# A gated delta-rule kernel: gates in two halves, most of the weight split moved into the loop, two comparisons moved to VectorE

## The edit

The gate values are computed in two halves of four sequences (`take`, `softplus`, `sums` and `exps` with h = 0, 1); some of their steps go to ScalarE. The split x lies in seven places, four of them in `yacc`, and is stored from ScalarE's queue. In `gates` only one and a half heads of W and W_out are split; the rest of both is split per item in the loop, in pieces of 96 and 32 columns, 12 items ahead. The norm weight, which scaled W_out before, now scales the transposed output in `x_copy` and `x_low`. The tokens for the residual are loaded into `yacc` in the loop. `store_split` no longer waits for its store. `ff_below` 1 and 2 run on VectorE, with new places in `ORDER`.

```diff
-AHEAD = 2
+LEAD = 12
+OP = H // B
 # gates, sync
-                load_w(f)                       # 16 pieces of W, each stored by store_w
-            for dst, src in loads[FIRST:]:      # cw, W_out, x_tok
-                sp.dma_start(dst, src).then_inc(more_in.sem, 16)
-            for i in range(WOUTS):
-                sp.wait_ge(wout_low.sem, i + 1)
-                sp.dma_start(wout_dram.rearrange("k p w h n -> p k w h n")[:, i * NK // WOUTS:(i + 1) * NK // WOUTS],
+            sp.dma_start(wraw[0][:, 0:HEADW].rearrange("p (k n) -> p k n", k=KT), w_columns(io, slice(0, 1), WCOL)).then_inc(wraw_in[0].sem, 16)
+            sp.dma_start(wraw[0][:, HEADW:].rearrange("p (h n) -> p h n", h=R), wout[0]).then_inc(wraw_in[0].sem, 16)
+            sp.dma_start(wraw[1][:, 0:PARTW].rearrange("p (k n) -> p k n", k=KT), w_columns(io, slice(2, 3), WCOL // 2)).then_inc(wraw_in[1].sem, 16)
...
+            for b in (0, 1, 2, 7):
+                sp.wait_ge(x_stored[b].sem, 16)
 # gates, scalar: the order of its steps
+            for b in range(4):
+                high(b)
+            store(0)
+            high(4)
+            exps(0)
+            for b in (5, 6, 7):
+                high(b)
+            square(0)
+            for b in range(1, 3):
+                store(b)
+            weights(0)
+            exps(1)
+            by_head(0)
+            square(1)
+            weights(1)
+            rows_copy(0)
+            store(7)
+            factors(0)
+            by_head(1)
+            for b in range(3, 7):
+                store(b)
+            rows_copy(1)
+            factors(1)
 # gates, vector
+            def softplus(h):
+                full = (slice(None),) * 4
+                ve.wait_ge(exp_abs.sem, h + 1)
+                link(nc.vector.tensor_scalar(s[full], half(e, h), 2.0, None, ALU.add))
+                link(nc.vector.reciprocal(s[full], s[full]))
...
+            take(0)
+            softplus(0)
+            take(1)
+            sums(0)
+            softplus(1)
+            sums(1)
-            nc.vector.tensor_scalar(wout[:, :, :], wout[:, :, :], nwt[:, 0:1], None, ALU.mult).then_inc(wout_ready.sem, 1)
 # gates, gpsimd
+            for i in range(2):
+                n = HEADW if i == 0 else PARTW
+                pool.wait_ge(ws_high.sem, 2 * i + 2)
+                nc.gpsimd.tensor_tensor(ws[i][:, 1, :], wraw[i][:, 0:n], ws[i][:, 0, :], ALU.subtract).then_inc(ws_low.sem, 1)
+                nc.gpsimd.tensor_tensor(os[i][:, 1, :], wraw[i][:, n:], os[i][:, 0, :], ALU.subtract).then_inc(ws_low.sem, 1)
 # delta_rule, sync
             def load_x(a, p, _):
+                if isinstance(a, int) and a == 2:
+                    for i in range(4):
+                        sp.wait_ge(x_stored[3 + i].sem, 16)
+                        n = slice(i * NB // 4, (i + 1) * NB // 4)
+                        sp.dma_start(yacc[:, n, :], io["x_tok"].rearrange("(n p) h -> p n h", p=128)[:, n, :]).then_inc(y_in.sem, 16)
             def load_raw(a, p, _):
-                sp.dma_start(wraw[:, :, :], w_columns(io, ds((a + AHEAD * B) % ITS, 1))).then_inc(wraw_in.sem, 16)
+                sp.dma_start(wraw[:, :, 0:WP], w_columns(io, ds(f, 1), WP)).then_inc(wraw_in.sem, 16)
+                sp.dma_start(wraw[:, :, WP:], io["W_out"].rearrange("(k h p) n -> k p h n", h=R, p=128)[ds(f // B, 1), :, :, ds((f % B) * OP, OP)]
+                             .rearrange("a p h n -> p (a h) n")).then_inc(wraw_in.sem, 16)
             def store_split(a, p, _):
-                sp.wait_ge(ws_out.sem, ws_out.at(a, 16))
+                sp.dma_start(wout_dram[ds(f // B, 1), :, :, :, ds((f % B) * OP, OP)].rearrange("a p q h n -> p (a q h) n"),
+                             ws[:, :, :, WP:].bitcast(f32).rearrange("p q k n -> p (q k) n")).then_inc(ws_out.sem, 16)
 # delta_rule, the drain: in ORDER ff_below 1 moves behind residual 2, ff_tern 1 behind residual 3, ff_below 2 and ff_tern 2 behind out 3
+            def ff_below(a, p, q):                  # on VectorE
+                if not ends(a) or q == 0:
+                    return
+                ve.wait_ge(ff_halved.sem, q + 1)
+                ve.wait_ge(ff_tern.sem, q)
+                nc.vector.tensor_scalar(below, FF_RAW[q], fhalf[:, 1, q:q + 1], None, ALU.is_lt).then_inc(ff_less.sem, 1)
```

More of the change, by code:

```diff
@@ L74, in build @@
             m["rowv"] = sa("rowv", [128, ITS, NU])
-            m["rows_dram"] = nc.dram_tensor("rows_scratch", (ITS, NC, R, C), f32, kind="Internal").ap()
+            m["wb"] = sa("wb", [128, 2, KT * WCOL], f32r)
+            m["nwt"] = sa("nwt", [128, 1])
+            m["x_stored"] = [Signal(nc, attention, f"x_stored{b}", 16) for b in range(B)]
+            m["rows_dram"] = nc.dram_tensor("rows_scratch", (ITS, NU, C), f32, kind="Internal").ap()
             m["rk_dram"] = nc.dram_tensor("rk_scratch", (1, NC * C), f32, kind="Internal").ap()
@@ L99, in signal @@
             return Signal(nc, ctx, name, per)
-        wout = sb("wout", [128, NV, H])
-        WOUTS, WH = 8, NV // 8
-        wparts = [sb(f"wparts{i}", [128, NK // WOUTS, 2, R, H], f32r) for i in range(2)]
+        HB = NB // 2
         wba = sb("wba", [128, KT, 2 * NV])
         xb = [m["home"][:, p, :].rearrange("p (k s) -> p k s", k=KT) for p in range(2)]
[L105 to L108, removed]
+        own = [sb(f"gxs{p}", [128, 2 * KT * S], f32r) for p in range(3)]
+        parked = yacc[:, :, :].rearrange("p n h -> p (n h)").bitcast(f32r)
+        SIZE = 2 * KT * S
+        places = [own[0][:, :], own[1][:, :], own[2][:, :]] + [parked[:, i * SIZE:(i + 1) * SIZE] for i in range(4)] + [own[0][:, :]]
+        xs = [t.rearrange("p (q k s) -> p q k s", q=2, k=KT) for t in places]
+        REST = LEAD - B
+        HEADW, PARTW = KT * WCOL, KT * REST * WP
+        wraw = [sb("gwraw0", [128, HEADW + R * H]), sb("gwraw1", [128, PARTW + R * REST * OP])]
+        ws1 = sb("gws1", [128, 2, PARTW], f32r)
+        os = [sb("gos0", [128, 2, R * H], f32r), sb("gos1", [128, 2, R * REST * OP], f32r)]
+        ws = [wb[:, :, :], ws1[:, :, :]]
         na = sb("na", [128, NV])
@@ L124, in gates @@
         rows = m["home"][:, 2, :].rearrange("p (b c) -> p b c", b=B)
-        pz = ctx.enter_context(nc.psum_tensor("pz", [128, 512], f32))
-        pg = [ctx.enter_context(nc.psum_tensor(f"pg{i}", [128, 512], f32)) for i in range(4)]
+        gt = [sb(f"ggt{h}", [128, B // 2, NK, NC, R]) for h in range(2)]
+        pz = [ctx.enter_context(nc.psum_tensor(f"pz{i}", [128, 512], f32)) for i in range(4)]
         pt = [ctx.enter_context(nc.psum_tensor(f"pt{i}", [128, 512], f32)) for i in range(2)]
@@ L131, in gates @@
         xs_high, xs_low, ws_high, ws_low = (signal(f"g_{n}") for n in ("xs_high", "xs_low", "ws_high", "ws_low"))
-        xs_out, wraw_in, ws_out = ([signal(f"g_{n}{p}", 16) for p in range(2)] for n in ("xs_out", "wraw_in", "ws_out"))
+        wraw_in, w_out = ([signal(f"g_{n}{i}", 16) for i in range(2)] for n in ("wraw_in", "w_out"))
         made_ones = signal("g_ones")
-        ba_mm, ba_out, x_ready, abs_ready, exp_a, exp_abs = (signal(f"g_{n}") for n in ("ba_mm", "ba_out", "x", "abs", "expa", "expabs"))
+        ba_mm, x_ready, abs_ready, exp_a, exp_abs, relu_ready, s_ready, s2_ready, p_done = (
+            signal(f"g_{n}") for n in ("ba_mm", "x", "abs", "expa", "expabs", "relu", "s", "s2", "p_done"))
         graw_ready, cum_mm, cum_out, dl_ready = (signal(f"g_{n}") for n in ("graw", "cum_mm", "cum_out", "dl"))
[L136 to L139, removed]
+        gt_ready, turn_mm, turn_out, chain = signal("g_gt"), signal("g_turn_mm"), signal("g_turn_out"), signal("g_chain")
+        rows_out = signal("g_rows_out", 16)
         block = ctx.enter_context(nc.Block())
@@ L144, in gates @@
             (na[:, :], io["A_log"].rearrange("(a n) -> a n", a=1).broadcast_to([128, NV])),
-            (nwt[:, :], io["norm_weight"].rearrange("(p a) -> p a", a=1)),
+        ]
+        more = [
             (triu[:, :], io["triu"]),
@@ L148, in gates, with half @@
             (cw[:, :, :], io["convw"]),
-            (wout[:, :, :], io["W_out"].rearrange("(h p) n -> p h n", p=128)),
-            (yacc[:, 0:NB // 2, :], io["x_tok"].rearrange("(n p) h -> p n h", p=128)[:, 0:NB // 2, :]),
-            (yacc[:, NB // 2:NB, :], io["x_tok"].rearrange("(n p) h -> p n h", p=128)[:, NB // 2:NB, :]),
-        ]
[L153 to L162, removed]
+            (m["nwt"][:, :], io["norm_weight"].rearrange("(p a) -> p a", a=1)),
+        ]
+        def half(t, h):
+            return t[:, h * HB:(h + 1) * HB]
         @block.sync
         def _(sp):
-            for dst, src in loads[:FIRST]:
-                sp.dma_start(dst, src).then_inc(consts_in.sem, 16)
             def load(b):
@@ L185, in store_w @@
[L185 to L189, removed]
+            sp.dma_start(*loads[0]).then_inc(consts_in.sem, 16)
             load(0)
+            for dst, src in loads[1:]:
+                sp.dma_start(dst, src).then_inc(consts_in.sem, 16)
             load(1)
```

(157 more changed lines are left out.)

180 lines of the change are left out of this document (58 added, 122 removed).

## What the kernel has to compute

```python
# x: (8, 512, 256); NK = 16 key heads, NV = 32 value heads of 128
qkvz = x @ W_qkvz                      # per key head: q, k, two v, two z
ba   = x @ W_ba
mixed = silu(causal_conv4(q, k, v))    # q, k, v after it
beta = sigmoid(b)
g    = -exp(A_log) * softplus(a + dt_bias)
core = chunk_gated_delta_rule(q, k, v, g, beta)   # g is cumulated in each chunk
y = core * silu(z)
y = y * rsqrt(mean(y * y) + 1e-6) * norm_weight
x = layernorm(x + y @ W_out)
# feed-forward with ternary weights: wu, wg, wd = ternary_quant(W_up, W_gate, W_down)
#   scale = mean|w|;  q = clip(round(w / scale), -1, 1) * scale
x = layernorm(x + (silu(x @ wu) * (x @ wg)) @ wd)
```

## Baseline

| | |
|---|---|
| measured, median of 3 | 4481.75 us (4481.39 to 4482.73) |
| profiled execution | 4478.33 us, span 4476.5 us |
| PE (matmul) busy | 94% of the span |
| DVE, ACT, POOL busy | 83%, 85%, 53% |
| PE in 100 to 150, 150 to 200, 400 to 600 us | 3.20 of 50, 14.67 of 50, 197.97 of 200 us |
| PE in 4200 to 4250 us | 27.67 of 50 us |
| main DMA queue | 364560 packets, 39.2% of 16 engines |
| packets under 512 B | 148240 of 365394 |

### Its profile

One profiled execution on the slowest core, in us unless ns is written; L12 is line 12 of the kernel. 1 busy time (PEld: TensorE's weight loads), 2 busy tenths in 40 slices (PEclk: granted clock), 3 DMA queues, 4 the chain that ended last, 5 costly groups with the idle time before them and its releaser, 6 DMA issues. The chain is left out here.

```text
span 4476.5 us, 139493 instructions
## 1 busy us (share of the span) xinstructions
PE 4213.7 (94%) x44246; PEld 3702.3 (83%) x44246; DVE 3714.5 (83%) x6630; ACT 3807.6 (85%) x10837; POOL 2369.6 (53%) x3365
## 2 busy tenths in 40 slices
PE   3399999999999999999999999999999999999788
PEld 2288888888888888888888888888888888888645
DVE  4288888888888888888888888888888888888656
ACT  1389999999999999999999999999999999999645
POOL 4455555555555555555555555555555555555444
PEclk9699999999999999999999999999999999999889
DMA  5543434434343443434344343433434343343200
GB/s 187 202 151 119 149 125 139 132 133 148 119 149 126 139 133 131 150 117 149 127 137 136 129 150 117 149 129 136 138 127 150 117 148 129 136 139 127 69 10 29
DMA packets 365394, 584.81 MB, mean 131 GB/s; under 512 B 148240, under 2 KB 228624, under 8 KB 347920
## 3 DMA queue, kind: packets, MB, share of 16 engines
q1 hardware_dynamic: 364560, 583.70, 39.2%
q10 hardware_dynamic: 768, 0.26, 0.0%
HBM read 533.81 MB, written 50.07 MB: 130 GB/s over the span
## 5 line engine op out<-in xcount | busy, mean ns | idle before, releaser
L992 DVE SCALAR_TENSOR_TENSOR conv<-ps,cws,conv 128x511 f32<-128x511 f32 (+2 forms) x1536 | 1085.5, 742 | 59.8 <-ACT conv L869 48.1
L675 PE MATMUL ps<-xb,wb 128*128 128x512 f32 x3072 | 837.4, 408 | 80.1 <-DMA wb<-w_scratch 71.7
L675 PEld LDWEIGHTS ps<-xb,wb 128*128 128x128 f32 x3072 | 541.2, 189 | 187.5 <-issue 92.7
L1035 DVE CAST_PREDICATED pl<-masks,ps 128x512 f16<-128x512 uint16 x768 | 546.8, 712 | 55.3 <-PE ps L737 32.5
L930 ACT ACTIVATE t<-ps 128x512 f16<-128x512 f32 x768 | 464.9, 605 | 119.1 <-PE ps L745 108.4
L1223 POOL TENSOR_TENSOR xo<-xo,zs 128x512 f32<-128x512 f32 x128 | 163.0, 1273 | 710.1 <-DVE xo L1086 710.1
L1223 POOL TENSOR_TENSOR xo<-xo,home 128x512 f32<-128x512 f32 x128 | 162.9, 1273 | 704.4 <-DVE xo L1086 704.4
L934 ACT ACTIVATE u<-ps 128x512 f16<-128x512 f32 x768 | 463.4, 603 | 43.7 <-PE ps L750 43.6
L835 PE MATMUL ps<-wo,xt 128*128 128x256 f32 x3072 | 429.3, 289 | 26.1 <-issue 24.2
L689 PE MATMUL ps<-wb,xb 128*128 128x256 f32 x3072 | 429.0, 289 | 0.0
L869 ACT ACTIVATE conv<-ps,cws 128x512 f32<-128x512 f32 x512 | 360.2, 704 | 69.2 <-PE ps L675 59.0
(11 more groups left out here) (185 smaller groups left out, 11686.5 us busy)
## 6 DMA issues: line engine op xcount, KB each, us to landing
xb<-x_scratch SPq DMA_DIRECT2D x128, 1024.0 KB, 5.8
wb<-w_scratch SPq DMA_DIRECT2D x128, 1024.0 KB, 5.6
decays<-rows_scratch SPq DMA_DIRECT2D x128, 512.0 KB, 3.6
wb<-w_scratch SPq DMA_DIRECT2D x128, 512.0 KB, 4.1
wo<-wout_scratch SPq DMA_DIRECT2D x128, 512.0 KB, 6.1
rk<-rk_scratch SPq DMA_DIRECT2D x128, 256.0 KB, 3.9
w_scratch<-wsplit SPq DMA_DIRECT2D x128, 192.0 KB, 3.1
wpiece<-in_Wqkvz SPq DMA_DIRECT2D x128, 96.0 KB, 2.0
```

The lines of the kernel that those rows point to most:

```text
L675: last = nc.tensor.matmul(proj_bank[c][:, :], wb[:, pw, k * WCOL + c * D:k * WCOL + (c + 1) * D], xb[p][:, px, k * S:(k + 1) * S], start=( ...
L992: nc.vector.scalar_tensor_tensor(out=conv[c][:, back:S], in0=proj_bank[c][:, 0:S - back], scalar=cws[p][:, c * TAPS + 3 - back:c * TAPS + ...
L1035: nc.vector.copy_predicated(halves(pl[l], l, 0), mask[:, None, :, :].broadcast_to([128, NU, C // (4 << l), 2 << l]), packed(p_bank, l)).th ...
```

## On the chip

Run time went down by 1.5%.

The kernel takes 4416.43 us (4415.99 to 4417.50) against 4482.24 us before, a ratio of 0.9853 with a 95% interval of 0.9839 to 0.9866. The profiled execution has a span of 4415.7 us (before 4476.5) and busy times that hardly differ: PE 4211.2 us (before 4213.7), DVE 3725.5 (3714.5), ACT 3842.3 (3807.6), POOL 2334.8 (2369.6). So the time was taken from waits of TensorE, not from its work.

The account below looks back on a forecast made before the run. The prediction took TensorE, 99% busy in the main loop, as the bound, with gains only at the two ends: 4481.75 - 69 (gates) - 10 (drain) + 4 (tokens) = about 4407 us, range 4390 to 4428.

Parts of the forecast that it names:

- Where the gain was to come from: Whole kernel: the main loop keeps TensorE 99% busy, so time can only come from the two ends, where TensorE waits.
- The end of the gates: Before the loop: second half ends near 88, its rows, factors and stores near 97 instead of 166; 69 us gained.
- The tokens in front of other loads: Loop start: 4 MB of tokens, loaded at the third sequence's fetch before other loads on that queue, give back 4 us.
- The drain: After the loop: gate product stands behind GpSimd's 5.43 us comparison; VectorE, idle there, takes 1.26 us a pass; 10 us gained.
- Nothing for the loop: Loop: split pieces a third larger and 768 more packets per item cost nothing; GpSimd 53%, DMA queue 39% busy.
- The strongest way to the slower side: Loop: small packets make W or key-norm loads late, 0.8 us per item, 102 us, kernel near 4509; chance of slower 0.03.

## Afterwards

### Why the prediction was right

**Main cause.** The change made the kernel faster because it took work out of the path to the first projection of the loop. In the trace that projection came 63.2 us sooner, at 112.70 in place of 175.88; the drain gave 9.7 more, and 12.1 were given back in the loop, which makes the 60.8 us by which the span shrank. A run of the old kernel with only the load, scaling, split and store of W_out left out, and the tokens loaded in the loop, had its first projection at 132.75. So about 43 us are that work, which stood behind the gate sums while TensorE waited. The rest of the new gates brought the other 20: with the new kernel's first half held back until all of x was there, the first projection came at 123.90, which puts 11.2 us on the early start. The remaining 8.9 us were not taken apart; fewer stores of rows and half of the exponentials done earlier are what is left to explain them.

The prediction was 4407 us and the kernel took 4416.43 us. In the traces the gates gave 5.8 us less than it took and the loop cost 8.2 us that it did not have.

**Where the gain was to come from (right).** The prediction argued that the loop, in which TensorE is 99% busy, could give nothing, and that both ends could. In the traces the gain is 63.2 us before the loop's first projection and 9.7 us in the drain, and the loop gave nothing.

**The end of the gates (right in kind, 69 us taken, 63.2 measured).** The prediction let the second half end near 88 and the stores near 97 us. VectorE ended the second half at 91.7 and the loop began at 102.46, so 3.7 of the 5.5 us by which it came late were there when VectorE ended. The step that was mis-sized took each engine's work at the durations it had had alone or in another company. First, VectorE's polynomial runs beside GpSimd's split of W. It did so before, too, but GpSimd's instructions then had 192 columns and now have up to 1536. Six equal steps of VectorE, two SBUF inputs and 1024 columns each, show it in the view of that line of the new kernel, first and second half (ns: least, median, most; then when the first and the last began):

```profile
L336 DVE SCALAR_TENSOR_TENSOR gp<-gp,gs x6: 1224/1225/4320, 39.3 to 49.6; 128x1024 f32<-128x1024 f32 x6
...
L336 DVE SCALAR_TENSOR_TENSOR gp<-gp,gs x6: 1225/1226/2721, 71.9 to 80.1; 128x1024 f32<-128x1024 f32 x6
```

and the timeline has the longest of them and GpSimd's subtraction:

```profile
39.95 3.85 POOL L374 TENSOR_TENSOR wb<-gwraw,wb 128x1536 fp32r<-128x1536 f32 x1 [1.24 <-ACT gos L256]
40.55 4.32 DVE L336 SCALAR_TENSOR_TENSOR gp<-gp,gs 128x1024 f32<-128x1024 f32 x1
```

The one step of 4.32 us overlaps GpSimd's subtraction of 3.85 us and ends 1.07 us after it; that of 2.72 us overlaps the one of 2.54 us. The Trainium skill, page SBUF — State Buffer, section "Who interferes with whom", states that a VectorE instruction with two SBUF inputs contends with a GpSimd instruction that reads SBUF, for ports that only one of them holds at a time. This trace agrees: the step takes 4.32 or 2.72 us with GpSimd at work and 1.22 us without. At 1.22 us each the twelve steps would have taken 14.7 us in place of 21.0, an estimate that puts 6.3 us on this. Second, the four stores of rows (gate values, which the loop reads back) that end the stage, 64 KB each, were issued behind 4.19 MB of x sent from another queue, and took 7.2 us to land where the fastest such store took 2.0; 0.20 of their 0.26 MB moved only from 100.5 us on, when x was through. That the loop would begin sooner with x stored earlier was not tried. If these 5.2 us count in full beside the 6.3, the two are more than the 5.5 us by which the loop began late, and the prediction had other steps too long; this was not taken apart. The Trainium skill, page DMA: Bandwidth & Descriptors, section "Issuing engines are not separate DMA queues", says that transfers begun by different engines share the same 16 DMA engines and interleave. This trace agrees: from 99 to 100 us each of the two queues moved 47 packets, 0.39 MB of x and 0.02 MB of rows.

**The tokens in front of other loads (right in kind, 4 us taken; the stretch grew by 3.9 and the tokens cost 5.4).** The prediction gave this back because 4 MB on the loop's own queue stand before what item 2 needs. The store of the key norms and the load that reads them back were 4.85 us apart there, and VectorE waited 3.36 us for the load. With an eighth of the tokens loaded they were 1.42 us apart, and the stretch from the first projection to that of item 3 fell from 62.93 to 57.56 us. That is 1.4 us less than the 58.99 us of the old kernel, which the forecast did not have, so that 4 and 3.9 agree so closely is luck.

**The drain (right, 10 us taken, 9.7 measured).** In the old kernel a comparison of 5.43 us on GpSimd, which runs its steps in order, stood before the gate product, in which the output is multiplied by silu(z). With the two comparisons alone put back on GpSimd it took 204.98 us from the first projection of item 125 of 128 to the last addition of the product with W_out; it is 195.21 with them on VectorE (192.15 to 195.34 in four other runs that have them there) and was 204.86 before.

**Nothing for the loop (wrong by 8.2 us).** The prediction set the third more of split work, the small packets and the norm weight's new place at zero, because GpSimd is 53% and the DMA queue 39% busy. From item 3 to item 125 the loop lost 8.2 us, 0.07 us for each item. The likeliest causes were taken out one at a time: this stretch was 3827.21 us without the norm weight in the copy and the subtraction, and 3827.02 us without the pieces of W_out, their packets and their part of the split. With the loop of the change it was 3826.83 us on the same chip, and with the loop of before 3823.09, so on that chip the loss is 3.7 us and neither removal took any of it away. The cause is open. The strongest way to the slower side, in which small packets make every item's loads late at 0.8 us each, did not occur.

### What to carry to other kernels

Work that stands alone behind the last result of a setup stage costs its whole length, so look first for what the next stage can do piece by piece; here that was 43 of 63 us, and splitting the setup arithmetic so that it starts on the first half of its input gave 11 more. When work of two engines is laid side by side, price it with the company it will have, and try to send the small stores on which a stage ends before the large ones on which nothing waits yet (this order was not tried here). On an engine that runs its steps in order, a long step of a side task is paid by the next step of the main chain, even if that engine is half idle.

### What the runs showed that was not expected

A wait of TensorE that was shortened by 6.5 us over the loop, in the run without the norm weight, left the loop's stretch where it was: 3827.21 us against 3826.83 us with the loop of the change on the same chip. Such a row names where an engine stood, not what the time would be without it.

A step of VectorE was stretched 3.5 times, from 1.22 to 4.32 us, by one instruction of GpSimd; before the change its six steps over 2048 columns took 14.79 us beside GpSimd, 2.46 each and so no more per column, and there the subtraction on GpSimd became longer, from 0.59 to 2.51 us. The lines of the kernel before:

```profile
66.65 0.59 POOL L355 TENSOR_TENSOR gws<-gwraw,gws 128x192 fp32r<-128x192 f32 x1
...
73.56 14.79 DVE L312 SCALAR_TENSOR_TENSOR gp<-gp,gs 128x2048 f32<-128x2048 f32 x6
...
73.81 2.51 POOL L355 TENSOR_TENSOR gws<-gwraw,gws 128x192 fp32r<-128x192 f32 x1
```
